# A two-layer kernel: VectorE's order of work in the last two sequences of the last feed-forward layer

### What does this kernel compute?

```python
def _L1_ffn_ref(x, w_in, w_out, w1, w2, wg, we, gb, eb):
    ...
    shared = _swiglu(flat @ w_in.T) @ w_out.T
    ...                                   # softmax by groups, the two best experts
    w_se = jnp.zeros((S, NUM_EXPERTS), x.dtype).at[jnp.arange(S)[:, None], topi].add(topv)
    h = _swiglu(flat @ w1.T)
    routed = jnp.zeros_like(shared)
    for e in range(NUM_EXPERTS):
        routed = routed + h * w_se[:, e:e + 1] @ w2[e].T
    return (shared + routed).reshape(Bs, Ts, C)
...
x = x + _L1_ffn_ref(_layernorm(x, axis=-1), ...)
```

### Which lines change?

For b = 6 the two gate products of sequence 7 stand ahead of all weighings of sequence 6, and its low part stands between the second and the third weighing. Before, they stood behind the first, the second and the third weighing. The other sequences keep their order, and no other engine's program changes.

```diff
             for b in range(B):
                 if b == 1:
                     low3(B - 1)
+                if b == B - 2:
+                    hidden(B - 1, 1)
+                    hidden_gated(B - 1, 1)
                 weigh(b, 0, 0)
-                if b + 1 < B:
+                if b + 2 < B:
                     hidden(b + 1, 1 - b % 2)
                 if b == 0:
                     apply3(B - 1)
                 if b >= 1:
                     final(b - 1)
                 weigh(b, 0, 1)
-                if b + 1 < B:
+                if b + 2 < B:
                     hidden_gated(b + 1, 1 - b % 2)
+                if b == B - 2:
+                    hidden_low(B - 1, 1)
                 weigh(b, 1, 0)
-                if b + 1 < B:
+                if b + 2 < B:
                     hidden_low(b + 1, 1 - b % 2)
                 weigh(b, 1, 1)
```

### What did one profiled run look like?

One profiled execution on the slowest core, in us unless ns is written; L12 is line 12 of the kernel. 1 busy time (PEld: TensorE's weight loads), 2 busy tenths in 40 slices (PEclk: granted clock), 3 DMA queues, 4 the chain that ended last, 5 costly groups with the idle time before them and its releaser, 6 DMA issues.

```text
span 557.6 us, 9810 instructions
## 1 busy us (share of the span) xinstructions
PE 519.6 (93%) x3302; PEld 444.1 (80%) x3302; DVE 402.4 (72%) x1076; ACT 270.5 (49%) x670; POOL 183.3 (33%) x284
## 2 busy tenths in 40 slices
PE   7998997887899999999999999999999998999986
PEld 5554555766798998998988998998999887898774
DVE  4899788594476676676676776776877866789873
ACT  2333343582565565565565566556656653122120
POOL 3778664261121121111211221221121211466465
PEclk9999999697999999999999999999999999999998
DMA  6410000000000000000000000000000000000000
GB/s 178 166 25 23 20 21 1 0 2 0 1 0 1 2 1 1 1 2 0 2 1 2 1 1 1 2 1 1 2 2 0 2 1 2 0 21 11 9 20 19
DMA packets 6912, 7.62 MB, mean 14 GB/s; under 512 B 1872, under 2 KB 6032, under 8 KB 6864
## 3 DMA queue, kind: packets, MB, share of 16 engines
q1 hardware_dynamic: 6864, 7.01, 4.3%
HBM read 5.96 MB, written 1.05 MB: 13 GB/s over the span
## 4 chain that ended last, share of the span: by engine, by line
PE 74%; DVE 16%; issue 4%; POOL 3%; ACT 2%; POOLq 0%; DVEq 0%; ACTq 0%
PE PS L268 13%; PE PS L1311 13%; PE PS L269 12%; PE PS L270 12%; PE PS L1267 5%; PE PS L1269 3%; PE PS L1113 2%; PE PS L1103 2%; PE PS L1119 2%; POOL early L340 2%; PE PS L1223 1%; DVE rank L798 1%; PE PS L1280 1%; DVE top L797 1%; PE PS L1101 1%
## 5 line engine op out<-in xcount | busy, mean ns | idle before, releaser
L411 POOL TENSOR_SCALAR_AFFINE_SELECT pT<-pT 128x256 f32<-128x256 f32 x128 | 49.0, 407 | 224.2 <-ACT pT L555 224.2
L567 ACT CAST q_hi<-PS 1x128 fp32r<-1x128 f32 x256 | 66.1, 258 | 98.7 <-PE PS L1280 96.4
L1311 PE MATMUL PS<-U,pT 128*128 128x129 f32 x768 | 96.3, 275 | 0.3 <-DVE X L869 0.3
L1311 PEld LDWEIGHTS PS<-U,pT 128*128 128x128 f32 x768 | 91.6, 193 | 0.4 <-issue 0.4
L869 DVE SCALAR_TENSOR_TENSOR X<-PS,rden,X 128x128 f32<-128x128 f32 x256 | 78.1, 346 | 4.5
L852 DVE TENSOR_REDUCE negm<-PS 128x2 f32<-128x512 f32 x64 | 44.3, 692 | 38.7 <-PE PS L1269 38.6
L841 DVE TENSOR_TENSOR q_lo<-PS,q_hi 128x512 fp32r<-128x512 f32 x64 | 44.2, 691 | 37.8 <-ACT q_hi L546 37.4
L555 ACT ACTIVATE pT<-PS 128x768 f32<-128x768 f32 x64 | 51.9, 812 | 24.0 <-PE PS L270 23.7
L1267 PE MATMUL PS<-x_hi,q_hi 128*128 128x256 f32 (+1 forms) x256 | 47.8, 298 | 0.0
L268 PE MATMUL PS<-q_lo,x_hi 128*128 128x512 f32 (+1 forms) x128 | 44.1, 344 | 0.5 <-ACT q_hi L567 0.5
L270 PE MATMUL PS<-q_hi,x_hi 128*128 128x512 f32 (+1 forms) x128 | 43.2, 337 | 0.0
(11 more groups left out here) (205 smaller groups left out, 1219.4 us busy)
## 6 DMA issues: line engine op xcount, KB each, us to landing
U<-in_wraw SPq DMA_DIRECT2D x4, 512.0 KB, 5.8
wstage<-in_wcut SPq DMA_DIRECT2D x16, 104.0 KB, 2.0
out<-X SPq DMA_DIRECT2D x8, 128.0 KB, 2.3
X<-in_x SPq DMA_DIRECT2D x1, 640.0 KB, 6.0
X<-in_x SPq DMA_DIRECT2D x1, 256.0 KB, 3.5
expand<-in_c_expand SPq DMA_DIRECT2D x1, 256.0 KB, 3.8
wqkv<-in_wqkv SPq DMA_DIRECT2D x1, 192.0 KB, 2.4
X<-in_x SPq DMA_DIRECT2D x1, 128.0 KB, 2.4
```

The costliest lines, as they stand in the source:

```text
L411: last = pool.affine_select(out=blk, in_=blk, compare_op=ALU.is_ge, fill=0.0, base=0, pattern=[[0, 2], [1, 128]], channel_multiplier=-1)
L567: last = act.copy(q_hi[0:1, k % RING, h, 128 * c:128 * c + 128], PS[row:row + 1, 1, 0:128])
L1311: last = pe.matmul(Y[:, h, c, :], pT[:, k % 2, o:o + 128], u129[:, p // 2 % RING, kt, 2 * (p % 2) + h, :], start=(kt == 0), stop=(kt == c))
```

### What were the times without the change?

| | |
|---|---|
| time, median of 3 runs | 559.44 us (558.96 to 560.38) |
| profiled execution | 559.34 us, span 557.6 us |
| PE busy | 519.6 us, 93% |
| VectorE (DVE) busy | 402.4 us, 72% |
| ScalarE (ACT) busy | 270.5 us, 49% |
| GpSimd (POOL) busy | 183.3 us, 33% |
| 517.00 to 526.00: PE, DVE, POOL busy; granted clock | 7.74, 6.95, 4.79 us; 1.00 |
| 526.00 to 536.00 | 10.00, 6.73, 6.73 us; 1.00 |
| 536.00 to 546.00 | 7.96, 6.73, 6.20 us; 0.85 |
| 546.00 to 557.60 | 6.07, 4.27, 5.15 us; 0.94 |

### What was predicted before the run?

GpSimd's sums hold the residual addition and the last sequence's second weighing until about 546.1 instead of 548.06, with GpSimd's unchanged final chain behind; 1.9 us off 559.44 gives 557.5 us, range 556.4 to 558.7.

### Did it help?

Change in run time: -0.48%.

The changed kernel took 556.88 us (median of 8 runs) beside 559.81 us for the kernel before in the same comparison. The medians lie 2.9 us apart. The ratio is 0.9952, with a 95% interval of 0.9934 to 0.9970, which is 2.7 us less, with 1.7 to 3.7 us inside the interval. The profiled execution took 556.22 us, with a span of 554.5 us.

The account below looks back on a forecast made before the run.

Parts of the forecast that it names:

- the products fit into the idle stretch ahead of the first weighing: VectorE, last sequence but one: two products of about 1.2 us each fill its 2.50 us wait; first weighing starts 0.55 us late.
- TensorE starts the last sequence 2.1 us earlier but not all of it is kept: First bank at about 541.5, no gap; GpSimd's sums and residual addition hold last sequence's second weighing until 546.1, not 548.06.
- 1 us is lost where the low part meets GpSimd's addition: GpSimd's first addition beside VectorE's low part: 1.46 us instead of 0.46, so 1 us of the earlier start is lost.
- The prediction's other case, 556.6 us if the low part did not block GpSimd: GpSimd's first addition is not blocked by the low part, giving a time near 556.6 us; no separate chance stated.
- The size, 1.9 us,: Whole kernel: last sequence's second weighing at about 546.1 instead of 548.06, unchanged GpSimd final chain behind, so 1.9 us off 559.44.

### Why was the prediction right, and where its sum was mixed?

The forecast was 557.5 us with a range of 556.4 to 558.7, 1.9 us under the 559.44 of the kernel before; measured were 556.88 us, 2.7 us less by the ratio of the comparison. Times in the last stretch are counted here from the start of VectorE's fourth weighing of sequence 5.

**The main cause.** The kernel became faster because the last sequence's gate products now run in a stretch in which VectorE had been idle, so that the four weighings of the sequence before come with fewer other instructions between them, GpSimd can add them up without a pause, and its sums end 0.97 us earlier (12.22 instead of 13.19 us). The residual additions wait for these sums, the last sequence's second weighing for them, and GpSimd's last additions for that. With the order alone, when TensorE ran at full clock in both, the end came 1.01 us earlier (22.51 against 23.52). A second part of the same size is there against one of the two traces of the kernel before and not against the other: behind TensorE's gap of 2.04 us its first bank of the last sequence ran at a low granted clock (0.52 and 0.62 in two stretches of 2 us) and took 2.70 us instead of 1.47, and the end was then 24.56. The changed kernel, which has no gap there and whose bank took 1.46 us, was 2.05 us ahead of that execution; that the gap brought the low clock about is not shown.

**That the products fit into the idle stretch ahead of the first weighing** was right. They ran from 1.35 to 3.93, and the first weighing came 0.65 us later than before (3.84 against 3.19), forecast 0.55. Moving the low part without them made the end 0.61 us later than in the kernel before at full clock (24.13 against 23.52, one trace each), and moving them without the low part gave the whole gain (22.51, and 556.60 us against the 556.88 of the change). Once the products are moved, the place of the low part is worth nothing.

**That TensorE starts the last sequence 2.1 us earlier but not all of it is kept, since GpSimd and the residual addition behind it hold that sequence's second weighing** was right, and in numbers close: TensorE's start measured 2.22 us earlier; second weighing forecast 13.06, measured 13.05; GpSimd's sums forecast to end at 12.26, measured 12.22. Two runs show that this chain sets the end and not TensorE. With TensorE's first bank of the last sequence done twice, everything of TensorE's behind it came 1.4 us later and the end stayed at 22.51. With the second weighing put ahead of the residual additions the end came 1.41 us sooner, at 21.10, and that kernel took 555.43 us against 556.88 of the changed one.

**That 1 us is lost where the low part meets GpSimd's addition** was right as an event, 2.19 us instead of 1.29, but no new loss: the kernel before lost the same in another addition, 1.46 instead of 0.46. With the low part moved back behind the third weighing the first addition was free, the low part itself then took 1.78 us instead of 1.22, and the next addition 1.59 instead of 0.74; the end was the same. The prediction's other case, 556.6 us if the low part did not block GpSimd, did not come about in any run: that the measured 556.88 us lie nearer to it than to 557.5 does not speak for it.

**The size, 1.9 us,** is the step that was mixed, and here the forecast had luck. It is the difference between the last sequence's second weighing as forecast, 13.06, and as read in the one trace of before, 15.02. The first was chained at full clock, while the second stood behind a slow bank. In a second trace of the same kernel this weighing came at 14.03. So the term for the kernel before held about 1.0 us that came with a low clock and not with the order, which the prediction did not name. It gave 1.9 us where the two first traces show 2.05 in the last stretch, but only 1.01 of it is the order's.

**What the median shows beyond that stays open.** 2.7 us, and 1.7 at least by its interval, is more than the order alone gives. The slow bank makes up at most 1.04 us more. The mean granted clock of each execution points to where the rest may lie. Beside the kernel with the products alone moved, the kernel before ran 19 times: nine executions had a mean clock of 0.978 and took 556.99 to 559.68 us (median 557.56), and ten had 0.972 to 0.975 and took 558.89 to 560.72 us (median 560.21). Of the 28 executions of the three kernels with the products ahead that were timed repeatedly, none was below 0.977. Against the nine alone, the products moved gave 1.0 us by medians and 1.5 us by means (556.60 and 556.73 us against 557.56 and 558.23). So about half of the 3.1 us between the medians of that comparison, or more, is a gain against executions of before with a lower clock. For the executions behind the 2.7 us the clock of the kernel before is not on record. None of the ten was traced; where in them the clock was low, and whether the gap that the change removes brought it about, is not shown.

The start of the fourth weighing of sequence 5 differed by 2.20 us between eight traces, 531.99 to 534.19, four of them with the changed order (531.99 to 534.19) and four with that of before (532.37 to 534.03), so there is no sign that the change did anything ahead of it.

This scatter has a visible mark: the granted clock tells two kinds of execution apart well ahead of the change. The stretches 140 to 145 and 125 to 135 in the trace of the changed kernel (length, busy us with instructions of PE, PEld, DVE, ACT and POOL, the granted clock, the DMA share and GB/s):

```profile
140.00:145.00 5.00, 4.69 (x33) 4.23 (x33) 0.82 (x3) 1.99 (x3) 0.78 (x2) 1.00 0.00 0
125.00:135.00 10.00, 7.28 (x39) 6.60 (x40) 3.75 (x12) 0.75 (x3) 1.07 (x3) 0.66 0.00 0
```

and in the second trace of the kernel before:

```profile
140.00:145.00 5.00, 4.57 (x20) 4.14 (x21) 0.97 (x2) 1.62 (x4) 0.00 (x0) 0.66 0.00 0
125.00:135.00 10.00, 6.21 (x37) 5.56 (x37) 4.24 (x12) 1.24 (x3) 1.56 (x3) 0.83 0.00 0
```

A clock of 0.66 or 0.67 in the five microseconds from 140 on was there in four of the traces, two of them with the new order of the products and two with the old one. From the first row maximum of the attention (about 138) to the fourth weighing of sequence 5 these four needed 396.2 to 396.4 us and the other four 394.7 to 394.8. That the clock is what makes this difference is not shown.

### What carries over to other kernels?

Before a gain is worked out from one trace, look at the granted clock in the rows it starts from: a bank of 2.70 us that is 1.47 us in another execution makes a term that no reordering earns surely. When an engine's long products are moved into its own idle stretch, follow what the next engines do with the pulled-in work until one of them is the last to wait. In the changed kernel it was a residual addition placed ahead of a weighing that did not need it, and swapping those two brought 1.41 us more.

### What did the runs show of the hardware?

VectorE and GpSimd made each other wait, in both directions, where VectorE read two SBUF buffers. In the changed kernel GpSimd's addition that began 0.17 us behind the low part took 2.19 us instead of 1.29, and with the low part moved back the low part began 0.59 us behind a running addition and took 1.78 us instead of 1.22; with the second weighing put ahead of the residual additions, VectorE's residual addition of two SBUF buffers took 1.11 us instead of 0.42 beside a running addition, while the one that reads PSUM began at the same time as such an addition and took its 0.42. The Trainium skill, "SBUF — State Buffer", section "Who interferes with whom", says that a VectorE instruction with two SBUF inputs contends with a GpSimd instruction that reads SBUF, that one with a single SBUF input does not outside its 2-port modes, and that the order of issue decides who waits. The traces agree in each of these cases.

The same gap did not bring the same clock. Behind 2.04 us of idle time TensorE's granted clock fell to 0.52 in a stretch of two microseconds (the 1.2 GHz level), behind 2.05 us in another execution of the same kernel, and behind 2.65 us in the kernel with the low part alone moved, it was 1.00 (2.4 GHz). The Trainium skill, "TensorE: Matmul & The Clock Gate", section "What's actually happening", says that the monitor behind the clock gate watches in a free-running window, which is not reset when a kernel starts. The two traces of the kernel before are in line with that, though no run here isolates it.
